# A graph network kernel on one core: half of the last network's layers moved in among the last chunk's gates

### What does this kernel compute?

```python
# x: 2048 x 256 f32, adj: 2048 x 2048 of 0 and 1
h = relu(layernorm(x))
# gated graph network, 5 steps, state = h at first
for _ in range(5):
    a_in  = adj   @ (state @ in_W.T  + in_b)
    a_out = adj.T @ (state @ out_W.T + out_b)
    a = concat([a_in, a_out, state])
    r = sigmoid(a @ r_W.T + r_b)
    z = sigmoid(a @ z_W.T + z_b)
    h_hat = tanh(concat([a_in, a_out, r * state]) @ h_W.T + h_b)
    state = (1 - z) * state + z * h_hat
x1 = x + tanh(state @ o1_W.T + o1_b) @ o2_W.T + o2_b      # the "two layers", the residual sum
# second network
h2 = relu(layernorm(x1))                                   # needs the "root"
s  = where(rowsum(adj) > 0, adj @ h2[:, 0], 0)
out = x1 + relu(h2 @ w_self.T + s[:, None] * w_neigh.sum(1)[None, :])
```

### Which lines change?

The second layer of chunks 0 and 1, with their residual sums, statistics, root and normalisation, moves in among the last chunk's gates; the third chunk's second layer, the transposes, the sum of the neighbour weights and the two neighbour sums behind the gates get a new order; the last banks of the hidden layer and the banks of the transposes are others; and the last two splits of the transposed tiles (`split_h2(2)` and `split_h2(3)`) move behind the first and the second output pair on VectorE. No operation is added or removed, but one wait on a new semaphore, `s_taken`. In the diff the first hunks of each function are ScalarE's, then VectorE's, then TensorE's.

```diff
--- before.py
+++ after.py
@@ -91,10 +91,10 @@
 COMBINED_BANKS = [2, 4, 2]
 OWN_W_BANKS = [4, 2, 3]
 X_BANKS = [2, 3]
-TH_BANKS = [(0, 1), (2, 3), (6, 7), (0, 1)]
+TH_BANKS = [(0, 1), (2, 3), (6, 7), (4, 5)]
 OUT_BANKS = [0, 1, 2, 3, 6, 7, 4, 5]
 OWN_BANKS = [6, 7, 4, 5]
-H2_BANKS = [(0, 1), (2, 4), (5, 0), (1, 2)]
+H2_BANKS = [(0, 1), (2, 0), (1, 2), (0, 3)]
 DEG_BANKS = [5, 6, 5, 6, 5, 6, 5, 6]
 
 
@@ -315,6 +315,7 @@
         h2_turned = sem("h2_turned")
         h2col_ready = sem("h2col_ready")
         s_summed = sem("s_summed")
+        s_taken = sem("s_taken")
         self_summed = sem("self_summed")
         self_parked = sem("self_parked")
         both_added = sem("both_added")
@@ -702,6 +703,13 @@
                     nc.scalar.activation(th[:, g, chunk_of(c)], bank[b], ACT.Tanh, bias=o1b[:, g:g + 1],
                                          scale=head_inv[:, O1:O1 + 1]).then_inc(th_ready, 1)
 
+            def normalise(c):
+                act.wait_ge(norm_ready, c // 2 + 1)
+                for j in range(4 * c, 4 * c + 4):
+                    ins = nc.scalar.activation(h2[:, j, :], x1[:, j, :], ACT.Relu, bias=shift[:, j:j + 1],
+                                               scale=rstd[:, j:j + 1])
+                ins.then_inc(h2_ready, 1)
+
             def chunk(K):
                 t, pos = divmod(K, CHUNKS)
                 final = K == CHUNKS * STEPS - 1
@@ -713,8 +721,9 @@
                 switch_on(K, 0)
                 split_rs(K, 0)
                 if final:
-                    split_final(1)
                     hidden_on(0)
+                    hidden_on(1)
+                    split_final(2)
                 if first_half:
                     if t == 0:
                         split_left(t, 0)
@@ -724,9 +733,7 @@
                         split_left(t, 3)
                 switch_on(K, 1)
                 split_rs(K, 1)
-                if final:
-                    hidden_on(1)
-                elif K == HEADS_AT:
+                if K == HEADS_AT:
                     split_final(0)
                 if first_half:
                     if t == 0:
@@ -738,6 +745,8 @@
                     copy_base(t, 4)
                     split_left(t, 7)
                 switch_on(K, 2)
+                if K == HEADS_AT:
+                    split_final(1)
                 if first_half:
                     split_left(t, 4 if t == 0 else 5)
                 elif second_half:
@@ -745,7 +754,7 @@
                     split_left(t, 8)
                 switch_on(K, 3)
                 if final:
-                    split_final(2)
+                    normalise(0)
                 else:
                     split_state(K + 1)
                 if first_half:
@@ -756,6 +765,8 @@
                     turned_heads()
                     turned_neigh()
                 switch_on(K, 4)
+                if final:
+                    normalise(1)
                 switch_on(K, 5)
 
             def finish_left(t):
@@ -872,17 +883,6 @@
                 if t < STEPS - 1:
                     finish_left(t)
 
-            hidden_on(2)
-            split_final(CHUNKS - 1)
-            hidden_on(3)
-
-            def normalise(c):
-                act.wait_ge(norm_ready, c // 2 + 1)
-                for j in range(4 * c, 4 * c + 4):
-                    ins = nc.scalar.activation(h2[:, j, :], x1[:, j, :], ACT.Relu, bias=shift[:, j:j + 1],
-                                               scale=rstd[:, j:j + 1])
-                ins.then_inc(h2_ready, 1)
-
             def turned_h2(c):
                 for f, b in enumerate(H2_BANKS[c]):
                     act.wait_ge(h2_turned, FT * c + f + 1)
@@ -897,9 +897,10 @@
                                          bank[OWN_BANKS[b % 4]].rearrange("p (t d) -> p t d", d=D),
                                          ACT.Copy, scale=head_inv[:, SELF:SELF + 1]).then_inc(self_parked, 1)
 
-            normalise(0)
-            normalise(1)
+            hidden_on(2)
+            split_final(CHUNKS - 1)
             turned_h2(0)
+            hidden_on(3)
             act.wait_ge(wsum_summed, 1)
             nc.scalar.activation(wsum_all, bank[3][:, 0:D], ACT.Copy).then_inc(wsum_ready, 1)
             turned_h2(1)
@@ -1316,6 +1317,12 @@
                 first_layer_taken(2 * c + 1)
                 first_layer_stats(c)
 
+            def norms(pair):
+                sl = slice(8 * pair, 8 * pair + 8)
+                inverse_root(sl)
+                nc.vector.scalar_tensor_tensor(shift[:, sl], mv[:, sl, 0], -1.0, rstd[:, sl],
+                                               ALU.mult, ALU.mult).then_inc(norm_ready, 1)
+
             def chunk(K):
 
                 t, pos = divmod(K, CHUNKS)
@@ -1351,6 +1358,9 @@
                 split_rs(K, 1)
                 if K == HEADS_AT:
                     split_final(0)
+                elif final:
+                    first_layer(0)
+                    first_layer(1)
                 add_degrees(K, 2)
                 if first_half:
                     if t == 0:
@@ -1361,6 +1371,10 @@
                 elif second_half:
                     split_left(t, 7)
                 keep_part(K, 0)
+                if K == HEADS_AT:
+                    split_final(1)
+                elif final:
+                    norms(0)
                 if first_half:
                     if t == 0:
                         split_left(t, 3)
@@ -1378,9 +1392,7 @@
                     split_left(t, 8)
                 keep_part(K, 1)
                 if final:
-                    split_final(2)
                     add_degrees(K, 4)
-                    first_layer_taken(0)
                 else:
                     split_state(K + 1, 0)
                     if K == HEADS_AT:
@@ -1393,8 +1405,6 @@
                         scale_heads()
                 update(K, 0)
                 add_degrees(K, 5)
-                if final:
-                    first_layer_taken(1)
                 if first_half:
                     if t == 0:
                         split_left(t, 5)
@@ -1470,12 +1480,6 @@
                 if t < STEPS - 1:
                     finish_left(t)
 
-            def norms(pair):
-                sl = slice(8 * pair, 8 * pair + 8)
-                inverse_root(sl)
-                nc.vector.scalar_tensor_tensor(shift[:, sl], mv[:, sl, 0], -1.0, rstd[:, sl],
-                                               ALU.mult, ALU.mult).then_inc(norm_ready, 1)
-
             def split_column(i):
 
                 sl = slice(8 * i, 8 * i + 8)
@@ -1499,23 +1503,20 @@
                                                    h2t[:, HI, f, chunk_of(c)],
                                                    ALU.mult, ALU.subtract).then_inc(h2t_split, 1)
 
-            first_layer_stats(0)
+            split_column(0)
             split_final(CHUNKS - 1)
-            first_layer(1)
-            norms(0)
-            split_column(0)
             first_layer(2)
+            split_h2(0)
             first_layer(3)
-            split_h2(0)
             norms(1)
             split_column(1)
             split_h2(1)
-            split_h2(2)
 
             nc.vector.tensor_scalar(deg_col[:, :], deg_col[:, :], 0.0, 1.0 / HEAD_SCALE, ALU.is_gt, ALU.mult)
             dve.wait_ge(s_summed, 1)
-            link(nc.vector.tensor_reduce(s_col[:, :], bank[3][:, 0:2 * TILES].rearrange("p (t s) -> p t s", s=2),
-                                         AX.X, ALU.add))
+            nc.vector.tensor_reduce(s_col[:, :], bank[3][:, 0:2 * TILES].rearrange("p (t s) -> p t s", s=2),
+                                    AX.X, ALU.add).then_inc(s_taken, 1)
+            dve.wait_ge(s_taken, 1)
             link(nc.vector.tensor_tensor(s_col[:, :], s_col[:, :], deg_col[:, :], ALU.mult))
 
             dve.wait_ge(wsum_ready, 1)
@@ -1537,6 +1538,8 @@
                 nc.vector.scalar_tensor_tensor(x1[:, rows, :].rearrange(flat), h2[:, rows, :].rearrange(flat), 0.0,
                                                x1[:, rows, :].rearrange(flat), ALU.max, ALU.add).then_inc(out_ready, 1)
                 if b == 0:
+                    split_h2(2)
+                elif b == 1:
                     split_h2(3)
 
         @block.tensor
@@ -1844,7 +1847,7 @@
                     pe.wait_ge(gate_on, G * (CHUNKS * STEPS - 1) + 4)
                 if c == 3:
 
-                    pe.wait_ge(o2_taken, 2)
+                    pe.wait_ge(state_new, FT * STEPS * CHUNKS)
                 for g, b in enumerate(TH_BANKS[c]):
                     for k in range(FT):
                         for j, (wp, xp) in enumerate(((HI, HI), (LO, HI), (HI, LO))):
@@ -1856,9 +1859,6 @@
                 pe.wait_ge(th_ready, FT * (c + 1))
                 for j in range(2):
                     b = 2 * c + j
-                    if c == 3:
-
-                        pe.wait_ge(state_new, FT * STEPS * CHUNKS)
                     for i in range(2):
                         for k in range(FT):
```

(34 more changed lines are left out.)

### Where does the old version spend its time?

The page is one execution under the profiler, slowest core; times in us unless marked ns, Lnnn a source line. Parts: engine busy times, 40 slices in busy tenths (PEclk is TensorE's granted clock), DMA queues, the critical chain, the costliest instruction groups (busy, mean ns, idle before and its releaser), DMA issues.

```text
span 1086.6 us, 13208 instructions
## 1 busy us (share of the span) xinstructions
PE 1066.1 (98%) x5431; PEld 526.0 (48%) x5431; DVE 661.1 (61%) x1003; ACT 381.6 (35%) x576; POOL 114.6 (11%) x107
## 2 busy tenths in 40 slices
PE   8799999999999999999999999999999999999997
PEld 6454444444444444444444454444444444444466
DVE  6898977687477228724732863373277337416687
ACT  4957323134232223322322333222233223223344
POOL 0319090000030000000000000000000000400000
PEclk9899999999999999999999999999999999999999
DMA  9930000000000000000000000000000021000002
GB/s 337 356 122 1 1 1 1 1 1 1 1 1 1 1 1 1 1 1 1 1 1 1 1 1 1 1 1 1 1 1 1 1 81 41 1 1 1 1 1 79
DMA packets 9675, 28.24 MB, mean 26 GB/s; under 512 B 776, under 2 KB 4752, under 8 KB 7568
## 3 DMA queue, kind: packets, MB, share of 16 engines
q1 hardware_dynamic: 9616, 27.40, 7.0%
HBM read 25.30 MB, written 2.10 MB: 25 GB/s over the span
## 4 chain that ended last, share of the span: by engine, by line
PE 91%; DVE 4%; ACT 2%; SPq 1%; DMA 1%; issue 1%; DVEq 0%; ACTq 0%
PE psum L1726 40%; PE psum L1708 36%; PE psum L1619 10%; PE psum L1811 1%; DMA work<-adj_dram 1%; SPq L380 1%; PE psum L1864 1%; PE psum L1605 1%; DVE psum L1195 0%; PE psum L1851 0%; ACT Xv L500 0%; DVE psum L1194 0%; DVE stats L1308 0%; PE psum L2012 0%; DVE Xv L1527 0%
## 5 line engine op out<-in xcount | busy, mean ns | idle before, releaser
L1726 PE MATMUL psum<-work,W 128*128 128x512 f16 x2160 | 469.4, 379 | 0.0
L1726 PEld LDWEIGHTS psum<-work,W 128*128 128x128 f16 x2160 | 211.4, 98 | 253.2
L1708 PE MATMUL psum<-Xv,Lp 128*128 128x512 fp8e4 x896 | 197.0, 379 | 0.0
L1708 PE MATMUL psum<-Xu,Lp 128*128 128x512 fp8e4 x896 | 196.6, 379 | 0.0
L1708 PEld LDWEIGHTS psum<-Xu,Lp 128*128 128x128 f16 x896 | 87.7, 98 | 104.8
L1708 PEld LDWEIGHTS psum<-Xv,Lp 128*128 128x128 f16 x896 | 87.7, 98 | 103.5
L641 ACT ACTIVATE psum<-psum,biases,inv 128x512 f32<-128x512 f32 x80 | 60.0, 750 | 211.2 <-DVE psum L1195 211.2
L1178 DVE SCALAR_TENSOR_TENSOR work<-work,u_scale 128x512 f16<-128x512 f32 x48 | 36.4, 758 | 130.4 <-ACT work L618 130.4
L1194 DVE SCALAR_TENSOR_TENSOR psum<-work,c_gate,psum 128x512 f32<-128x512 f16 x120 | 89.8, 749 | 26.9 <-PE psum L1726 25.7
L465 POOL TENSOR_TENSOR work<-work 128x512 f32<-128x512 f32 x16 | 20.8, 1300 | 703.7 <-ACT work L587 703.7
L1195 DVE SCALAR_TENSOR_TENSOR psum<-work,c_gate,psum 128x512 f32<-128x512 f16 x120 | 90.7, 756 | 4.2
(11 more groups left out here) (180 smaller groups left out, 900.5 us busy)
## 6 DMA issues: line engine op xcount, KB each, us to landing
work<-adj_dram SPq DMA_DIRECT2D x16, 1024.0 KB, 7.2
Xv<-x_dram SPq DMA_DIRECT2D x8, 256.0 KB, 7.8
Xv<-x_dram SPq DMA_DIRECT2D x4, 512.0 KB, 8.4
out_dram<-Xv SPq DMA_DIRECT2D x8, 256.0 KB, 2.0
Xu<-L_gnn_r_W_dram SPq DMA_DIRECT2D x1, 768.0 KB, 6.9
Xu<-L_gnn_z_W_dram SPq DMA_DIRECT2D x1, 768.0 KB, 8.8
Xu<-L_gnn_h_W_dram SPq DMA_DIRECT2D x1, 768.0 KB, 10.3
Xu<-L_gnn_o_W_dram SPq DMA_DIRECT2D x2, 256.0 KB, 3.2
```

The costliest lines, as they stand in the source:

```text
L1708: last = mm(bank[SET_BANKS[d][b]], Lp[:, part, piece, i, :], moving(d, p, right, i), start=(fresh and i == 0 and part == HI), stop=(i == H ...
L1726: last = mm(b, W16[:, wp, q, k, m * P:(m + 1) * P], src, start=(first and i == 0 and j == 0), stop=(final and i == len(kts) - 1 and j == 2))
```

### What were the times without the change?

| | before |
|---|---|
| median of 3 runs | 1087.49 us |
| the profiled execution's own time | 1088.6 us |
| its span in the trace | 1086.6 us |
| TensorE (PE) busy | 1066.1 us, 98% |
| VectorE (DVE) busy | 661.1 us, 61% |
| ScalarE (ACT) busy | 381.6 us, 35% |
| mean granted TensorE clock | 0.993 |

### What was expected?

TensorE was taken to bound up to the last gates' end, VectorE the tail. Waits of 3.06 us removed against about 2.5 us added, the gain not reaching the end in full: no change, 1087.0 us, range 1084.5 to 1089.2.

### What happened to the run time?

Slower: a run takes 0.52% more time than it did.

The changed kernel takes 1093.85 us, the median of 4 runs (1093.07 to 1095.14), against 1087.73 us before (median of 4, 1086.95 to 1088.03): ratio 1.0052, 95% interval 1.0036 to 1.0068. That is slower by 5.7 us by the ratio (1087.73 x 0.0052). The forecast was 1087.0 us, 1084.5 to 1089.2.

What follows compares the result with a forecast made beforehand.

Steps and rivals of the forecast that it cites:

- the wait of 1.05 us ahead of the second chunk's first layer: TensorE idle before that layer: removed, as both first layers run in a row; 1.05 us.
- the one of 1.14 us ahead of the third chunk's transposes: TensorE idle before the transposes at 1066.22 us: removed, as other products now stand there; 1.14 us.
- the 0.87 us ahead of the last second layer: TensorE idle there: removed, filled by the column sum of the neighbour weights; 0.87 us.
- a new wait behind the third chunk's first layer: Among the last gates: TensorE waits about 2.5 us for the hidden tanh, put at 1047.1 us.
- The root was put at 2.9 us: VectorE's added root among the gates: 2.9 us from the row at 1049.85 to first use at 1052.75.
- the last six own-term groups: Behind the gates on TensorE: net of waits removed and added, they start some 0.6 to 0.9 us earlier.
- the strongest way to slower: Clock also falls to 0.50 around 1048 us, 1.6 us more, plus a ScalarE queue wait: 1089.8 us; slower had 0.16.
- its own wait of 1 us on ScalarE's queue: In the slower case: one more wait of about 1 us on ScalarE's queue, part of the 1089.8 us.
- VectorE closes the tail: At the end: fourth neighbour addition starts at about 1076.3 to 1076.7 us, and 10.1 us follow as before.
- The 1 us more: First own terms at 1072 us: 1 us more won if their half clock stays away; chance 4 in 10.

Runs made afterwards that it cites:

- short sums: The changed kernel with three quarters of both neighbour sums left out (32 products of two columns each instead of 128): 1091.20 us, ratio 1.0026.

### Why was the prediction wrong?

The prediction forecast no change, 1087.0 us; the kernel became slower by 5.7 us (ratio 1.0052).

The main cause: the first pair's residual sums, statistics and root stand between the last gates on VectorE, in the one chain that leads to the last gate's tanh, and behind it to the third chunk's hidden tanh. TensorE, which no longer has the second chunk's second layer to do at that point, waits 4.2 us for it, and its granted clock then falls to 0.50 (1.2 GHz). With the root (and the normalising, which runs in ScalarE's idle time) put behind the gates again, the wait was 1.6 us, the clock behind it stayed at 1.00 and the kernel took 1090.29 us, 1.0019 of the time before (1.0009 to 1.0028) against 1.0052 (1.0036 to 1.0068) as changed. That is 3.6 of the 5.7 us, the part that is shown; where the rest went is read from the traces.

Point by point:

- That the change adds and removes no matmul, and that the wait of 1.05 us ahead of the second chunk's first layer and the one of 1.14 us ahead of the third chunk's transposes go: right. So do the 0.87 us ahead of the last second layer. It is 3.1 us won, as forecast.
- That VectorE's added work makes a new wait behind the third chunk's first layer: right in kind, mis-sized. 2.5 us were forecast and 4.2 us measured. TensorE ends that first layer where the prediction had it, 34.3 us behind the final chunk's first hidden layer against 34.1. The third chunk's hidden tanh ends 38.4 us behind it, and not 36.6 as forecast. The prediction added up VectorE's work and named no idle time. In the trace VectorE stands idle for 2.87 us, because the split of the third chunk's state is next on its list and ScalarE gets to that split's first half only behind four hidden tanhs, at 1018.95 us. It makes up none of that: the moved sums and statistics end at 1032.0 us, and only then comes the third gate's sum, with the root still to follow. No run puts that split ahead of the tanhs, so how much of the wait is its doing stays open. The Trainium skill says, page "TensorE: Matmul & The Clock Gate", section "Architectural detail: the array is 16× 32×32, not 1× 128×128", that ScalarE and VectorE are strictly first in, first out; the trace agrees, as the next gate's sum, whose products end at 1018.80 us, starts only behind the split, at 1021.20 us.
- The root was put at 2.9 us, from its first row to the first normalising. It takes 2.7 us in both kernels; in the kernel before ScalarE still had a hidden tanh to end before it could normalise.
- That the last six own-term groups (products with w_self) would start 0.6 to 0.9 us earlier: this step failed. Counted from the final chunk's first hidden layer they start 6.0 us later. The sum held waits alone and put the clock at nothing. The waits are 1.2 us longer, and three half clocks that were not there ahead of these groups take about 5 us. For the stretch ahead of these groups the clock stood only in the sentence on the strongest way to slower, as a fall around 1048 us that costs 1.6 us; it fell at 1049, at 1066 and once more at 1073 us. The first fall is the one that sentence had, and the second layer under it took 1.7 us longer (5.42 us against 3.73). The two others, and a wait of 4.2 us, it did not have, and its own wait of 1 us on ScalarE's queue did not come.
- That the first fall comes from the wait: shown in the traces. With 16 matmuls in the wait the second layer behind it took 3.73 us and not the 5.4 that it took as changed, and so it did with the wait cut to 1.6 us. The first of these runs took 1092.56 us, which can't be told from 1093.85 us by the intervals.
- The later two falls aren't an aftermath of the wait: they stand in the runs with the wait filled and with the root moved. The one on the first own terms is gone in the one trace in which the neighbour sum ahead of them is cut to a quarter. Which order or length keeps the clock up there stays open: the kernel before has a sum of the same length ahead of its first own terms, which run at full clock, and the new gates with the old order behind them took 1096.98 us, with even longer half clocks.
- That VectorE closes the tail, with its last split now ahead of the fourth neighbour addition and 10.1 us behind that one's start: right. The addition starts at 1081.22 us, right behind that split, and 10.2 us follow. That it would start at about the same time as before was wrong together with the start of the own terms: counted from the first hidden layer it comes 5.7 us later.

```profile
1080.03 1.28 DVE L1502 SCALAR_TENSOR_TENSOR state_t<-psum,state_t 128x512 f16<-128x512 f32 x2
1081.22 0.87 DVE L1528 SCALAR_TENSOR_TENSOR Xv<-Lp,s_col,Xv 128x256 f32<-128x256 f32 x2
```

- The 1 us more, with 4 chances in 10, was to come if the half clock on the own terms at 1072 us stayed away. It did stay away there: 72 products took 8.02 us and not 9.67. From the start of these groups to the end there are 15.0 us after against 15.3 before, so 0.3 us came of it. What comes late ahead of these groups arrives in full. With the tail's two splits back in their old places the kernel took 1095.07 us (1.0046 to 1.0076 of the time before), so nothing is won there.

Of the 5.7 us some 2 are left with the root and normalising moved back. There the trace shows the waits at 2.7 us against 3.1 before, and two half clocks ahead of the last own-term groups against none; these groups start 3.0 us later than before. No run takes these two away by themselves, so that this is where they went is read from the trace and not shown.

### What carries over to other kernels?

Work that is moved from behind a stage to between its steps is free only on an engine whose own chain doesn't end that stage: lay out each engine's list in order, idle time included, up to the last result of the stage, and ask what the next engine still has to do when it comes. A block of independent work that follows a dependent one is a filler; if it is moved ahead, a wait takes its place, and the wait is paid for twice where TensorE's clock falls behind it. Where short products and transposes follow, count the clock into the likeliest case and not into the worst alone.

### What did the runs show of the hardware?

- A wait of 4.2 us between matmuls was followed by some 3.4 us at a granted clock of 0.50 in two traces (the changed kernel, and the one with the old order behind the gates) and by about 6.8 us in two (with the tail's splits put back, from 1047.5 us on, and with short sums, from 1048.2 us on). In the last two the clock fell while TensorE was still idle, and the second layer behind took 6.34 and 6.15 us and not 5.42. With waits of 1.6 and 1.0 us, or of 0.8 us behind matmuls, there was no fall at that place.
- The clock fell also with TensorE counted as 100% busy: behind 128 products of two columns (3.35 us) 24 products of 256 columns took 4.45 us and not 2.78. The kernel before ran the same pair at full clock, so a fall there isn't certain.
- 4.8 us of TensorE's work less, in a kernel whose TensorE is 98% busy, gave a ratio of 0.9994 (0.9985 to 1.0004): from 1046.5 us on its chain ran over VectorE and ScalarE alone.
